# A quarter of the fourth source gather, moved from POOL's indirect transfer to single-row transfers of the sync engine

## The diff under test

From group 6 on, the last 32 of the 512 source rows of a group are fetched by SP. It reads 16 indices into registers, issues 16 transfers of one row (512 bytes) each, and does the same once more behind the store of its step. At its step t it does so for group t+5. POOL's fourth source gather then has 96 indices in place of 128. TensorE waits for both before it turns the source rows. SP also waits once for the index lists.

```diff
+BY_ROW = 6
+ROWS_BY_ROW = 32
...
+        def gathered_by_row(g):
+            return 16 * ROWS_BY_ROW * len(range(g, BY_ROW - 1, -AHEAD))
...
+            def gather_by_row(g, part):
+                q, c = g % AHEAD, QUAD * g + QUAD - 1
+                if part == 0 and g >= AHEAD:
+
+                    sp.wait_ge(turned, turn_place[g - AHEAD + 1, "src"] + 1)
+                n = ROWS_BY_ROW // 2
+                first = P - ROWS_BY_ROW + part * n
+                _, index = nc.values_load_multi_w_load_instructions(
+                    list_rows[c % P:c % P + 1, c // P, SRC, first:first + n], engines=[mybir.EngineType.SP],
+                    min_val=0, max_val=N - 1, skip_runtime_bounds_check_because="a source is a row of x")
+                for p in range(n):
+                    sp.dma_start(src_x[first + p:first + p + 1, q, QUAD - 1, :], x[bass.ds(index[p], 1), :]).then_inc(row_gathered[q], 16)
...
+            sp.wait_ge(lists_in, 16 * 6)
             for t in range(STEPS + 2):
                 if has_nodes(t + 3):
                     load_x(t + 3)
                 if 2 <= t + 2 < GROUPS:
                     load_same(t + 2)
+                if BY_ROW <= t + 5 < GROUPS:
+                    gather_by_row(t + 5, 0)
                 if has_nodes(t - 2):
                     store(t - 2)
+                if BY_ROW <= t + 5 < GROUPS:
+                    gather_by_row(t + 5, 1)
...
                     pe.wait_ge(src_gathered[q], gathered(t - 1))
+                    if t - 1 >= BY_ROW:
+                        pe.wait_ge(row_gathered[q], gathered_by_row(t - 1))
...
                 for j in range(QUAD):
-                    pool.indirect_dma_start(src_x[:, q, j, :], None, x[:, :],
-                                            bass.IndirectOffsetOnAxis(ap=src_i[:, c + j:c + j + 1], axis=0)).then_inc(src_gathered[q], 16)
+                    n = P - ROWS_BY_ROW if g >= BY_ROW and j == QUAD - 1 else P
+                    pool.indirect_dma_start(src_x[0:n, q, j, :], None, x[:, :],
+                                            bass.IndirectOffsetOnAxis(ap=src_i[0:n, c + j:c + j + 1], axis=0)).then_inc(src_gathered[q], 16)
```

More of the change, by code:

```diff
@@ L188, in gnn_resnorm @@
             sem(n) for n in ("checks_made", "last_dst_in", "far_made", "any_far_made"))
-        src_gathered, dst_gathered, scattered = (
-            sems(n, AHEAD) for n in ("src_gathered", "dst_gathered", "scattered"))
+        src_gathered, dst_gathered, scattered, row_gathered = (
+            sems(n, AHEAD) for n in ("src_gathered", "dst_gathered", "scattered", "row_gathered"))
         turned, turn_copied = sem("turned"), sem("turn_copied")
```

## The program it belongs to

```python
edge_input = jnp.concatenate([x[src], x[dst]], axis=-1)
h = relu(edge_input @ msg_w1 + msg_b1)
message = h @ msg_w2 + msg_b2
messages = segment_sum(message, dst, num_segments=100000)
u = relu(jnp.concatenate([x, messages], axis=-1) @ upd_w1 + upd_b1)
out = layernorm(x + u @ upd_w2 + upd_b2)      # over the 128 features
```

## Where the time went without the edit

| | before |
|---|---|
| median of 3 runs | 767.11 us |
| the profiled execution | 766.81 us, span 765.2 us |
| PE busy in 200 to 300, 400 to 500, 500 to 600, 600 to 700 us | 99.97, 100.00, 92.32, 92.80 us |
| POOL busy in the same stretches | 76.47, 76.32, 76.23, 76.23 us |
| PE's idle time that ends with a landing of dst_x, turning | 19.9 us in 8 waits |
| SP: waits before stores; before loads of node_x | 322.9 us in 48; 307.2 us in 45 |
| DMA share, 400 to 500 us | 0.61 |
| all transfers | 148.33 MB, 43744 packets |

### Profiler output for the unedited kernel

One profiled execution on the slowest core, in us unless ns is written; L12 is line 12 of the kernel. 1 busy time (PEld: TensorE's weight loads), 2 busy tenths in 40 slices (PEclk: granted clock), 3 DMA queues, 4 the chain that ended last, 5 costly groups with the idle time before them and its releaser, 6 DMA issues.

```text
span 765.2 us, 14742 instructions
## 1 busy us (share of the span) xinstructions
PE 702.6 (92%) x4521; PEld 582.8 (76%) x4521; DVE 688.0 (90%) x1505; ACT 654.5 (86%) x1429; POOL 577.5 (75%) x599
## 2 busy tenths in 40 slices
PE   2999999999999999999999999989898898899750
PEld 1888888888888888888888888878787787788630
DVE  4799999999999999999999999989898898989830
ACT  1699999999999999999999999989898898899850
POOL 5777777777777777777777777777777777777776
PEclk9999999999999999999999999999999999999955
DMA  5856656656656666566566566565565564644332
GB/s 151 283 179 224 210 185 226 220 177 222 222 189 212 218 201 212 203 217 214 187 229 216 179 223 223 181 215 200 187 200 195 168 222 166 227 128 144 105 129 68
DMA packets 43744, 148.33 MB, mean 194 GB/s; under 512 B 13760, under 2 KB 21650, under 8 KB 31123
## 3 DMA queue, kind: packets, MB, share of 16 engines
q1 hardware_dynamic: 24849, 110.37, 40.4%
q0 software_dynamic: 18816, 37.01, 16.6%
HBM read 84.79 MB, written 64.30 MB: 195 GB/s over the span
## 4 chain that ended last, share of the span: by engine, by line
PE 61%; POOL 24%; issue 10%; DMA 2%; POOLq 1%; SPq 1%; DVE 0%; ACT 0%
PE out_ps L382 19%; PE turned_ps L342 12%; POOL out L829 8%; POOL dst_x L824 8%; POOL src_x L819 8%; PE pre_ps L350 5%; PE out_ps L369 5%; PE pre_ps L347 4%; PE pre_ps L348 4%; PE edge_ps L401 4%; PE edge_ps L347 3%; PE edge_ps L350 3%; PE edge_ps L348 3%; DMA dst_x<-in_x,dst_t 1%; POOLq L834 1%
## 5 line engine op out<-in xcount | busy, mean ns | idle before, releaser
L512 ACT ACTIVATE node_z<-node_z,shift,scale 128x128 f32<-128x128 f32 x735 | 302.9, 487 | 0.0
L829 POOL DMA_INDIRECT out<-edge_z,out_t x196 | 194.9, 995 | 59.8 <-issue 58.2
L819 POOL DMA_INDIRECT src_x<-in_x,src_t x192 | 187.3, 976 | 58.5 <-issue 55.5
L824 POOL DMA_INDIRECT dst_x<-in_x,dst_t x192 | 186.0, 969 | 58.5 <-issue 57.3
L382 PEld LDWEIGHTS out_ps<-w_out,node_u 128*128 128x128 f32 x1568 | 206.7, 192 | 6.8 <-ACT node_u L494 0.7
L382 PE MATMUL out_ps<-w_out,node_u 128*128 128x128 f32 x1568 | 206.8, 275 | 0.1
L614 DVE BATCH_NORM_STATS2 stats<-node_z 128x6 f32<-128x256 f32 x392 | 149.5, 423 | 1.8
L593 DVE TENSOR_TENSOR node_xT<-turned_ps,node_xT 128x512 fp32r<-128x512 f32 x196 | 134.3, 685 | 11.7 <-ACT node_xT L486 5.6
L609 DVE TENSOR_TENSOR node_z<-out_ps,node_x 128x512 f32<-128x512 f32 x196 | 133.1, 679 | 5.2 <-PE out_ps L382 5.2
L494 ACT ACTIVATE node_u<-pre_ps,b_u 128x512 f32<-128x512 f32 x196 | 133.6, 682 | 4.1 <-PE pre_ps L350 3.1
L486 ACT ACTIVATE node_xT<-turned_ps 128x512 fp32r<-128x512 f32 x196 | 114.8, 586 | 7.9 <-PE turned_ps L342 7.9
(11 more groups left out here) (95 smaller groups left out, 964.6 us busy)
## 6 DMA issues: line engine op xcount, KB each, us to landing
node_x<-in_x SPq DMA_DIRECT2D x49, 1024.0 KB, 5.1
out<-node_z SPq DMA_DIRECT2D x48, 1024.0 KB, 4.1
same<-goes_on SPq DMA_DIRECT2D x49, 128.0 KB
out<-edge_z,out_t POOLq DMA_INDIRECT x196
src_x<-in_x,src_t POOLq DMA_INDIRECT x192
dst_x<-in_x,dst_t POOLq DMA_INDIRECT x192
out<-node_z SPq DMA_DIRECT2D x1, 832.0 KB
w_upd<-in_L_gnn_upd_w SPq DMA_DIRECT2D x1, 128.0 KB, 4.8
```

The source lines that it names most:

```text
L512: scaled = act.activation(z, z, ACT.Identity, bias=shift[:, t % 2, b:b + 1], scale=scale[:, t % 2, b:b + 1])
L819: pool.indirect_dma_start(src_x[:, q, j, :], None, x[:, :], bass.IndirectOffsetOnAxis(ap=src_i[:, c + j:c + j + 1], axis=0)).then_inc(src_ ...
L824: pool.indirect_dma_start(dst_x[:, q, j, :], None, x[:, :], bass.IndirectOffsetOnAxis(ap=dst_i[:, c + j:c + j + 1], axis=0)).then_inc(dst_ ...
L829: pool.indirect_dma_start(out[:, :], bass.IndirectOffsetOnAxis(ap=index[:, j:j + 1], axis=0), rows[:, j, :], None, bounds_check=N - 1, oob ...
```

## Timing with the edit

Run time went up by 22.7%.

The kernel after takes 941.81 us (median of 4 runs, 938.56 to 942.53) beside 767.08 us of the kernel before, a ratio of 1.2273 with a 95% interval of 1.2242 to 1.2304. Its profiled execution has a span of 940.9 us.

The account below looks back on a forecast made before the run. POOL was taken to bound the kernel; its shorter gather would save some 7 us while SP's longer step stayed hidden, giving 760 us, range 755 to 800 us; chances 0.58 faster, 0.12 within 0.2%, 0.30 slower.

Parts of the forecast that it names:

- POOL bounds the kernel before, and what it saves comes off the end: POOL's indirect transfers run without a real pause to 761.80 us; what a group saves shortens the time almost whole.
- What POOL saves: In POOL's fourth source gather, 32 of 128 indices fewer: 0.16 us a group, times 43 some 7 us.
- What a row costs SP: In SP's step, 32 issues at 0.33 to 0.40 us each with register work: 10.5 to 13 us.
- The reads of the indices: In SP's step, register reads come on top of the issues; no row prices them, no separate size was given.
- Up to about 15.3 us a step of SP nothing shows at the end: In SP's step: loads run three steps ahead, rows five, so a step up to about 15.3 us costs nothing.
- The way to slower that was named: In SP's step: reads and addresses make a row 0.5 us, step 17 us, time about 840 us; slower overall 0.30.

## Looking back

### Why the prediction was wrong

The main cause: SP, which was idle most of the time, was given more work in a step than the kernel's pace allows. Its step became 19.17 us, POOL's group is 12 indirect transfers of about 1.27 us, 15.3 us, and 43 steps times the difference of 3.9 us is 166 us of the 175 us lost; the remaining 9 us I don't trace further. SP's stores then came late: POOL waited 175.5 us for them and VectorE 162.9 us. With SP's row transfers alone, into a tile nobody uses, and POOL's gather left whole, the kernel took 942.2 us; with as many transfers a step at constant row numbers it took 768.5 us, level with 767.5 us before. So it is neither the bytes nor the number of transfers, but the time that SP needs to read 32 indices and to form 32 addresses on top of the issues.

- **POOL bounds the kernel before, and what it saves comes off the end: nothing speaks against it, but it was not put to a test.** POOL's indirect transfers run without a pause to the end. With 24 rows a group the steps of the node rows were longer (14.67 us beside 14.43) and TensorE was busy 88.2 us instead of 92.8 between 600 and 700 us, and the time stayed, so neither of these sets it. But no run made POOL's work shorter by more than about 1 us.
- **What POOL saves: failed.** I took two thirds of a gather's 0.97 us as proportional to its indices, 0.16 us a group and 7 us in all. With the 96-index gather alone the kernel took 767.66 us, ratio 0.9997 (0.9985 to 1.0008). The gather went from 0.94 or 0.95 to 0.91 us and the next one from 0.94 to 0.96: 0.02 us a group, under 1 us in all. Between 128 and 96 indices the time is nearly all fixed, and the change left the number of POOL's instructions at 12 a group. The forecast of a faster kernel stood on this term.
- **What a row costs SP: mis-sized, and with it the step.** I took 0.33 to 0.40 us with its register work and got 10.5 to 13 us for 32 rows. Measured: 0.41 us a row, 13.20 us, just over the upper end (0.228 us in the issue, 0.037 and 0.029 us in two register instructions, the rest between instructions). With the reads of the indices, the next point, it is 0.56 us a row.
- **The reads of the indices: named but never priced, and with them the step passed the limit.** They stand in 1.42 us ahead of the first 16 rows and 3.19 us ahead of the second, 4.61 us a step. 13.20 + 4.61 + 1.16 us for the three large issues + 0.20 us of small gaps is 19.17 us. Without the 4.61 us the sum would be 14.6 us, under 15.3; yet not all of it need be the reads, since with constants and no reads the 16 rows behind the store still took 1.4 us more than the 16 ahead of it. The Trainium skill, page "DMA: Bandwidth & Descriptors", section "Latency and other measured facts", puts the floor of such a load at about 600 ns; the shortest here took 1.144 us with 16 indices and 0.920 us with 12, both above that floor, so the trace agrees.
- **Up to about 15.3 us a step of SP nothing shows at the end: borne out, as far as it was bracketed.** With 24 rows a group SP's step was 14.67 us and the kernel took 768.4 us; with 32 rows, put all behind the store, 18.07 us and 900.4 us; as in the change, 19.17 us and 941.8 us. Nothing was measured between 14.67 and 18.07 us.
- **The way to slower that was named: right mechanism, sized too small.** It had a row cost SP 0.5 us with reads and addresses, a step of 17 us, SP setting the pace, and 840 us. With the measured 0.56 us a row, 19.17 us a step, the same sum gives 767 + 43 times 3.87, 933 us. I had put the range's upper end at 800 us, though a step only 0.8 us over the limit leads there (43 times 0.77 is 33 us).

The reads and the address arithmetic can be told apart only roughly. With constants and no reads SP's work in a step was 12.2 us (0.35 and 0.43 us for load and flags, 4.87, 0.37 for the store, 6.19), so that both are worth about 7 us. The rows' runs are 3.6 us shorter there when each is taken at the 4.81 us measured ahead of the store (13.20 less 9.62); I put the rest, 3.4 us, down to the reads. A run that was to keep the reads and drop the arithmetic had lost the reads in compiling. By this estimate either part alone brings the step to 15.6 or 15.8 us, close to the limit of 15.3 us on the wrong side; that wasn't measured.

The Trainium skill, page "Perfetto Trace Analysis", section "What 'DMA-bound' means", lists as one of the ways to be bound by DMA that the issuing engine's sequencer track is solid with DMA slices, as opposed to busy DMA engines. The trace agrees in part: SP's waits before stores and loads fell from 630 us to 54 us while the DMA share fell from 0.61 to 0.45, but of a step's 19.17 us only 8.5 us are issues (32 of 0.228 us and 1.16 us for the large ones), the rest is index reads, register instructions and gaps.

### What to carry to other kernels

Before work goes to an idle queue, add up its whole step, the register reads and address instructions too, and hold it against the kernel's pace; the time is flat up to the pace (14.67 us a step: 768.4 us) and climbs by the excess times the number of steps beyond it (19.17 us: 941.8 us). An unpriced term in a sum that ends within 1 or 2 us of a limit repeated 43 times makes the range wide on that side. And if an instruction is to be made cheaper by giving it fewer elements, look first whether its time goes with them: here a quarter fewer indices took 0.03 us from 0.94.

### What the runs showed that was not expected

- A gather of 96 indices costs 0.91 us beside 0.94 for 128, and the instruction behind it is 0.02 us longer. The two of 104 between 400 and 430 us in the run with 24 rows a group were longer than with 128, 0.98 us.
- A read of indices right behind a 1 MB store stands in a gap of 3.19 us, behind the 128 KB `same` transfer in one of 1.42 us. With constants and no reads, something behind the store stalls as well: the run of 16 rows there takes 6.20 us in the mean, against 4.81 us ahead of it, and single issues took up to 1.84 us.
- Moving all rows behind the store made a step 1.10 us shorter: there 32 rows and the second read took 15.12 us, and the gap with the first read 1.57 us. The store, which in that order follows a 1 MB load within 1 us, took 9.7 us (median) from issue to landing, beside 4.2 us in the order of the change.
- TensorE's granted clock, 1.00 from 100 to 500 us before, of its levels of 1.2 and 2.4 GHz the upper one, averaged 0.90 to 0.95 in the same stretches once TensorE was idle in most steps, and 1.00 again in the run with 24 rows (200 to 600 us).
